# A graph network of four layers on one core: dense work spread over the passes, and biases, logits and spread as 128-row products

## Chip, cores and metric

One NeuronCore of one Trainium2 chip. The metric is the time of one execution in device microseconds (us), the median of several runs. The engines are TensorE (PE: matmul; PEld: its weight loads), VectorE (DVE), ScalarE (ACT), GpSimd (POOL) and SyncE (SP), which issues most plain DMAs; GpSimd issues the indirect ones (gathers and scatters of rows).

## What is computed

50,000 nodes with 256 features, 12,500 undirected links (25,000 directed edges) and a self loop on each node, sorted by destination. Four layers follow each other, each with a residual sum and a layer norm or a norm by the root mean square. Cut to what matters:

```
h  = prelu(hconv(x, W1, b1), a); x1 = norm(prelu(hconv(h, W2, b2) + x, a) + x)     # two mean-convolutions there and back: four hops
x2 = norm(gatv2(x1, W_s, b_s, W_r, b_r, a_w, a_b) + x1)                            # 8 heads of 32
x3 = rmsnorm(gat(x2, W, att) @ Wp + bp + x2)                                       # 4 heads of 32, then 128 -> 256
y  = norm(l2norm(relu(gat(x3, W, att) + bias)) + x3)                               # 4 heads of 64
```

In gatv2 a row's message is `x1 @ W_s + b_s`, and its logit is `leaky_relu(sent + received) . a_w + a_b` for each head; messages are summed with softmax weights over a node's edges.

## The kernel before

**Two kinds of work.** Nodes without links need no graph: for them every layer is a plain product. They are the *dense groups*, nd = 49 groups of 512 rows. Everything else is *link work*: the edges lie in ng = 50 link groups of 4 chunks of 127 edges (one row of 128 carries a segment over from the chunk before), and the link groups are gone through seven times. Pass p handles link group i as q = 50 p + i. Passes 0 to 3 are the four hops of the first layer (`hop0` to `hop3`: a product of gathered rows with a 0/1 matrix `sf`; its last row is copied into the next chunk's input by ScalarE, line 1316). Pass 3 also makes x1 and the table of the next layer: `x1a`, `x1b`, `sqv`, `sv`, `rs`, `sh`, `norm`, then `tp` (transposes of `res` into `xl_t`), `tab` (products with W_s), `r` (with W_r), `ez`, `ew`, `es`. Passes 4, 5 and 6 are the three attention layers: `zq`, `zl`, `lgt` (pass 4) or `sl`, `frs`, `logit`, `scan` (5, 6), then `max`, `spr`, `exp`, `vals`, `mine`, `lead`, `agg0` to `agg3` (products of line 1168, each followed on VectorE by `carry_row`, line 2032 to 2035), `merge` and the norm; pass 5 has `tz` and `wp` (product with Wp) besides.

**The dense groups.** Group d is fetched by `xin` (four indirect DMAs, line 2310, `x_in`), turned (`x`), and goes through `w1`, `w2`, `yb` (which writes `y1t`), the three products `y1r`, `l1` and `l2` that read `y1t`, `ta`, `t3`, `t3t`, `l3`, `hd`, `ud`, `ln` and `dst` (four indirect DMAs, line 2338). The small statistics of several groups are taken together, so group d ends five ticks (`sums`, `root`, `ratio`) after it began, and needs the groups behind it to have begun.

**The order of the work.** A planner written in the kernel (`Plan`, called by `schedule`) knows for each part an engine (T, S, V, G, Y for TensorE, ScalarE, VectorE, GpSimd, SyncE), a length in us, what it must come after, a rank, and for TensorE the PSUM bank. It puts the parts on the engines in the order of the earliest start; among those that can start within 0.1 us it takes the lowest rank. Link parts have rank q, dense parts (`dense_parts`) 1,000,000 and more. The orders are then fixed: each engine goes through its own list, and semaphores keep the data right.

**Where the biases of layers 2 and 3 are.** `xb` on GpSimd (line 2419) adds b_s (`bs_c`, centred) to x1 in pass 3 and the bias of layer 3 (`bc`) to x2 in pass 4, after `norm` and after `tp` has read the rows; SP's store `xst` waits for it (`l_xb`). The received part carries b_s as well (`br` = b_r + b_s).

**Logits of pass 4.** `lgt` multiplies by `awb`, 128 x 8, so its output lies on 8 partitions; ScalarE adds a_b and writes `lgt` on 8 partitions; `spr` multiplies per chunk once with `sm` (128 rows) and once with `lgt` (8 rows), both 16 columns wide (lines 1156 and 1157).

A product of f32 operands is two MATMUL instructions in the profile, a transpose is one.

Of the kernel before, what the change touches and what calls it, by code (L numbers as in the profile page):

```python
# [137 lines left out]
def dense_parts(plan, nd):  # L138
# [20 lines left out]
    for d in range(nd):  # L159
        add(("G", "xin", d), 5.2, [spots, ("T", "x0", d - 2), ("T", "x1", d - 2)], landing=2.5)  # L160
# [41 lines left out]
def schedule(nd, ng, raw):  # L202
# [56 lines left out]
    dense_parts(plan, nd)  # L259
# [8 lines left out]
    def put(part, length, after=(), **more):  # L268
        add(part, length, after, rank=float(part[2]), **more)
# [5 lines left out]
    for p in range(7):  # L275
# [9 lines left out]
        for i in range(ng):  # L285
# [90 lines left out]
            if p in (3, 4, 5):  # L376
                if p < 5:
                    put(("G", "xb", q), 2.5, here("Ttp0", "Ttp1"))
                put(("Y", "xst", q), 0.35, here("Snorm" if p == 5 else "Gxb"), landing=3.0)
# [9 lines left out]
                for k in range(parts):  # L389
                    put(("T", f"tab{k}", q), {3: 1.85, 4: 1.2, 5: 1.0}[p], here("Stp0", "Stp1"), bank="ring", emptied=here(f"{te}tab{k}"))  # L390
# [11 lines left out]
            if p >= HOPS:  # L402
# [5 lines left out]
                if p == HOPS:  # L408
# [6 lines left out]
                    put(("T", "lgt", q), 1.8, here("Vzl"), bank="ring", emptied=here("Slgt"))  # L415
# [10 lines left out]
                put(("T", "spr", q), 1.8 if p == HOPS else 1.0, here("Vmax", "Sselm"), bank="ring", emptied=here("Vspr"))  # L426
# [36 lines left out]
def build_program(nc, a, out):  # L463
# [52 lines left out]
    with ctx:  # L516
# [42 lines left out]
        bs_c = sb("bs_c", [P, FEAT])  # L559
# [6 lines left out]
        awb = sb("awb", [P, 2, heads1])  # L566
# [47 lines left out]
        with ExitStack() as tmp:  # L614
# [14 lines left out]
            bs_raw = tb("bs_raw", [P, FEAT])  # L629
# [25 lines left out]
            for i in range(1, bits):  # L655
# [29 lines left out]
            (seg, src_r, raw_r, last_r, inv_r, open_r, other_r, total_r, host_r, own_r, out_r, want_r) = (  # L685
                tb(f"row_{t}", [lanes, half, P]) for t in ("seg", "src", "raw", "last", "inv", "open", "other", "total", "host", "own", "out", "want"))
# [4 lines left out]
            pull_a, pull_b = reused(dst_f, 0), reused(dst_f, 1)  # L691
            steps_x, step_x, host_x = reused(dst_x, 0), reused(dst_x, 1), reused(src_x, 0)
# [35 lines left out]
        l_mo = sb("l_mo", [P, 2, 8, K])  # L728
        l_ss = sb("l_ss", [P, 2, 4, K])
# [1933 lines left out]
```

## Time and profile before

| | |
|---|---|
| median of 3 runs | 6217.73 us (6206.28 to 6221.13) |
| profiled execution, its own time | 6221.89 us |
| its span, first to last instruction | 6219.6 us |
| instructions | 78807 |
| granted TensorE clock, mean (1.0 is 2.4 GHz) | 0.802 |
| busy: PE, DVE, ACT, POOL | 72%, 62%, 49%, 55% of the span |
| HBM | 565.74 MB read, 340.13 MB written |

"Busy" is the union of the instructions of one engine. In the rows, `out<-in` are the program's names for the tiles, L1168 is line 1168 of the kernel, "idle before" is the time the engine stood still just before, and behind the arrow is what ended it. A group's mean is in ns, everything else in us. The clock of a stretch is a mean over its two levels, 0.5 (1.2 GHz) and 1.0 (2.4 GHz).

### The profile page before, as it was taken

Reading aid. Unit: us, or ns where it says so; the run is one execution under the profiler, and the core shown is the slowest. Engines: PE = TensorE matmul, PEld = TensorE weight load, DVE = VectorE, ACT = ScalarE, POOL = GpSimd, SP = SyncE. Lnnn points to the kernel's source line nnn. Section 1 sums busy time; section 2 is a strip of 40 time slices with the busy share of each in tenths; the row PEclk is TensorE's granted clock in tenths of the full one; section 3 lists DMA queues with packets and bytes.
Section 4 is the critical chain, followed back from the end, with each engine's and each line's share of the span. In section 5 each row is a group of like instructions: output and inputs, shape, how many; then the busy total and the mean of one; then the engine's idle time right before and its main releaser. Section 6 shows DMA issues by size and latency. Waiting matters only on the chain. (4 is left out here: it accounts for less than half of the span.)

```text
span 6219.6 us, 78807 instructions
## 1 busy us (share of the span) xinstructions
PE 4454.8 (72%) x19370; PEld 3243.1 (52%) x19370; DVE 3877.3 (62%) x10667; ACT 3048.2 (49%) x8955; POOL 3404.8 (55%) x2982
## 2 busy tenths in 40 slices
PE   0243336668988788888888889888878988655554
PEld 0111113445655556667766667666667777543443
DVE  8422112224555557778877677877777777587786
ACT  0132223334567766666665454555545545355555
POOL 1566764553346555666664565666533334266675
PEclk9555558889999989999999888888889989755555
DMA  1476533223345544555543444444334444344443
GB/s 37 152 240 217 196 111 95 92 94 117 109 138 172 174 154 165 179 175 175 172 170 120 145 160 158 159 157 159 120 119 148 148 145 149 117 147 147 146 148 101
DMA packets 360218, 905.76 MB, mean 146 GB/s; under 512 B 69943, under 2 KB 144159, under 8 KB 359770
## 3 DMA queue, kind: packets, MB, share of 16 engines
q1 hardware_dynamic: 249578, 626.47, 29.4%
q0 software_dynamic: 110192, 274.25, 15.0%
q8 instruction: 166, 2.72, 0.2%
q14 instruction: 282, 2.31, 0.1%
HBM read 565.74 MB, written 340.13 MB: 146 GB/s over the span
## 5 line engine op out<-in xcount | busy, mean ns | idle before, releaser
L1059 PE MATMUL psum<-got,sf 128*128 128x256 f32 x1600 | 644.7, 492 | 693.7 <-issue 437.1
L2310 POOL DMA_INDIRECT got<-hop,end_i x600 | 633.5, 1056 | 703.9 <-PE psum L1059 422.8
L2310 POOL DMA_INDIRECT got<-tab,end_i x600 | 686.8, 1145 | 393.4 <-PE psum L1168 225.9
L1059 PEld LDWEIGHTS psum<-got,sf 128*128 128x128 f32 x1600 | 322.5, 230 | 973.3 <-issue 764.3
L1168 PE MATMUL psum<-got,sf 128*128 128x264 f32 (+2 forms) x1200 | 485.2, 496 | 382.4 <-DVE got L2035 287.5
L1316 ACT COPY got<-psum 1x256 f32<-1x256 f32 x796 | 281.1, 353 | 641.7 <-remote 310.2
L1168 PEld LDWEIGHTS psum<-got,sf 128*128 128x128 f32 x1200 | 243.4, 245 | 503.7 <-DVE got L2035 341.9
L1961 DVE TENSOR_TENSOR res<-psum,own 128x512 f32<-128x512 f32 x300 | 206.3, 688 | 428.0 <-issue 147.5
L1302 ACT CAST sf<-s 128x512 f32<-128x512 uint8 x350 | 215.0, 615 | 506.6 <-DVE s L1950 219.2
L1206 ACT ACTIVATE squares<-res,l_sv 128x256 f32<-128x256 f32 x600 | 297.1, 496 | 242.4 <-DVE l_sv L1936 203.2
L1354 ACT ACTIVATE res<-res,l_mo 128x256 f32<-128x256 f32 x600 | 310.6, 588 | 133.9 <-DVE l_mo L1924 133.3
L1194 ACT COPY xl_t<-psum 128x512 f32<-128x512 f32 x400 | 217.9, 584 | 249.7 <-remote 130.0
L1320 ACT ACTIVATE res<-res,invc 128x256 f32<-128x256 f32 x600 | 270.8, 498 | 114.9 <-DVE res L1961 62.3
L987 PE MATMUL psum<-xl_t,w 128*128 128x512 f32 x400 | 212.0, 679 | 119.8 <-ACT xl_t L1194 108.3
L965 PE MATMUL psum<-ident,res 128*128 128x128 f32 x1600 | 240.7, 299 | 78.9 <-ACT res L1354 32.5
L2310 POOL DMA_INDIRECT x_in<-in_x,didx x196 | 208.6, 1064 | 130.6 <-PE psum L965 73.1
L2390 POOL TENSOR_TENSOR l_mo<-l_mo,power 128x4 f32<-128x4 f32 x150 | 170.7, 1138 | 198.6 <-DVE l_mo L1992 197.0
L2423 POOL DMA_INDIRECT out<-res,out_i x200 | 206.6, 1033 | 124.6 <-ACT res L1354 68.5
L965 PEld LDWEIGHTS psum<-ident,res 128*128 128x128 f32 x1600 | 201.6, 154 | 139.5 <-issue 44.9
L2310 POOL DMA_INDIRECT own<-in_x,own_i x200 | 202.8, 1014 | 130.5 <-issue 74.0
L2338 POOL DMA_INDIRECT out<-hd,didx x196 | 202.0, 1031 | 128.8 <-ACT hd L1267 72.7
L2310 POOL DMA_INDIRECT got<-in_x,src_i x200 | 202.5, 1012 | 61.5 <-issue 59.8
(508 smaller groups left out, 12981.8 us busy)
## 6 DMA issues: line engine op xcount, KB each, us to landing
own<-hop SPq DMA_DIRECT2D x150, 512.0 KB
x_t<-res SPq DMA_DIRECT2D x150, 512.0 KB
xo<-x_t SPq DMA_DIRECT2D x150, 512.0 KB
hop<-res SPq DMA_DIRECT2D x100, 512.0 KB
tab<-tab SPq DMA_DIRECT2D x50, 536.0 KB
own<-tab SPq DMA_DIRECT2D x50, 536.0 KB
r_t<-rec_b SPq DMA_DIRECT2D x50, 528.0 KB
rec_b<-r_t SPq DMA_DIRECT2D x50, 528.0 KB
```

What stands on the lines that cost most here:

```text
L965: i = T.transpose(o[:, k * P:(k + 1) * P], src[:, k, c * P:(c + 1) * P], ident[:])
L987: i = T.matmul(o, w1[:, c, f * P:(f + 1) * P], rows_t[:, c, :], start=(c == 0), stop=(c == 1))
L1059: T.matmul(o, sf_of(q)[:, k * P:(k + 1) * P], got_of(q)[:, k * FEAT:(k + 1) * FEAT], start=(p < 3), stop=True).then_inc(at("l_agg"), 1)
L1168: T.matmul(bank(3 + k % 2)[:, 0:g.ext], sf_[:, k * P:(k + 1) * P], got_of(q)[:, k * g.width:k * g.width + g.ext], start=True, stop=True).t ...
L1194: S.copy(dst, filled_bank(eng, name, q)[:, 0:dst.shape[1]]).then_inc(at("s_out"), 1)
L1206: i = S.activation(squares[:, k, :], src[:, k, :], ACT.Square, bias=bias, scale=scale, accum_out=acc[:, k:k + 1])
L1302: S.copy(sf_of(q), s8_of(q)[:, 0:ROWS]).then_inc(at("l_sf"), 1)
L1316: S.copy(got_of(to)[0:1, c * FEAT:(c + 1) * FEAT], bank(3 + h // 2)[0:1, (h % 2) * FEAT:(h % 2 + 1) * FEAT]).then_inc(at("l_carry"), 1)
L1320: m = S.mul(res_of(q)[:, k, :], res_of(q)[:, k, :], invc[:, k, i:i + 1])
L1354: m = S.activation(res_of(q)[:, k, :], res_of(q)[:, k, :], ACT.Identity, bias=l_mo[:, par, 7, k:k + 1], scale=l_mo[:, par, 6, k:k + 1])
L2310: eng.indirect_dma_start(out=dst, out_offset=None, in_=table, in_offset=bass.IndirectOffsetOnAxis(ap=idx, axis=0), bounds_check=rows_ - 1, ...
L2423: eng.indirect_dma_start(out=out, out_offset=bass.IndirectOffsetOnAxis(ap=out_i[:, k, i:i + 1], axis=0), in_=res_of(q)[:, k, :], in_offset ...
```

## The change

1. `dense_parts` gets ng, and `xin` of group d may not be planned before the gather of link group 50 + 300 d // 49 (50 is the first of pass 1, 343 that of the last dense group, in pass 6).
2. `xb` is gone from passes 3 and 4. `tab` of pass 3 begins each 256 columns with a product of the identity with b_s (`bs`), `wp` of pass 5 with one of the identity and `bc`. `br` is b_r alone. `xst` waits for `norm`.
3. `awb` has 128 columns, `lgt` 128 partitions, and the second product of `spr` reads all 128 rows. a_b is added from `ab_0`, zero beyond the 8 heads.
4. The planner's lengths: `tab` of pass 3 1.85 to 2.28, `wp` 1.05 to 1.48, `lgt` 1.8 to 1.1, `spr` of pass 4 1.8 to 1.1.
5. Small tiles are cut to what is used (`l_mo`, `l_ss`), and four row tiles of the preparation lie in other scratch tiles.

```diff
-def dense_parts(plan, nd):
+def dense_parts(plan, nd, ng):
...
-        add(("G", "xin", d), 5.2, [spots, ("T", "x0", d - 2), ("T", "x1", d - 2)], landing=2.5)
+        add(("G", "xin", d), 5.2, [spots, ("G", "gather", ng + 6 * ng * d // nd), ("T", "x0", d - 2), ("T", "x1", d - 2)], landing=2.5)
...
-                    put(("T", f"wp{h}", q), 1.05, here("Stz"), bank="ring", emptied=here(f"Vwp{h}"))
+                    put(("T", f"wp{h}", q), 1.48, here("Stz"), bank="ring", emptied=here(f"Vwp{h}"))
...
-                if p < 5:
-                    put(("G", "xb", q), 2.5, here("Ttp0", "Ttp1"))
-                put(("Y", "xst", q), 0.35, here("Snorm" if p == 5 else "Gxb"), landing=3.0)
+                put(("Y", "xst", q), 0.35, here("Snorm"), landing=3.0)
...
-                    put(("T", "lgt", q), 1.8, here("Vzl"), bank="ring", emptied=here("Slgt"))
+                    put(("T", "lgt", q), 1.1, here("Vzl"), bank="ring", emptied=here("Slgt"))
...
-        def half_product(eng, name, q, h, rows_t, w, width=FEAT):
+        def half_product(eng, name, q, h, rows_t, w, width=FEAT, bias=None):
...
+                if bias is not None:
+                    T.matmul(here, ident[:], bias[:], start=True, stop=False)
                 for c in range(2):
-                    i = T.matmul(here, rows_t[:, c, k * P:(k + 1) * P], w[:, c, :], start=(c == 0), stop=(c == 1))
+                    i = T.matmul(here, rows_t[:, c, k * P:(k + 1) * P], w[:, c, :], start=(c == 0 and bias is None), stop=(c == 1))
...
-                    m = T.matmul(o[0:g.heads, :], awb[:, c, :], z[:, par, c * ROWS:(c + 1) * ROWS], start=(c == 0), stop=(c == 1))
+                    m = T.matmul(o, awb[:, c, :], z[:, par, c * ROWS:(c + 1) * ROWS], start=(c == 0), stop=(c == 1))
...
-                        m = T.matmul(o[:, k * w:(k + 1) * w], lgt[0:g.heads, par, k * P:(k + 1) * P], ident[0:g.heads, 0:w], start=False, stop=True)
+                        m = T.matmul(o[:, k * w:(k + 1) * w], lgt[:, par, k * P:(k + 1) * P], ident[:, 0:w], start=False, stop=True)
...
-                    m = T.matmul(here, zt[:, k * P:(k + 1) * P], wp[:], start=True, stop=True)
+                    T.matmul(here, ident[:], bc[:], start=True, stop=False)
+                    m = T.matmul(here, zt[:, k * P:(k + 1) * P], wp[:], start=False, stop=True)
...
-                S.activation(lgt[0:heads1, par, :], o[0:heads1, :], ACT.Identity, bias=ab[0:heads1, 0:1]).then_inc(at("s_out"), 1)
+                S.activation(lgt[:, par, :], o, ACT.Identity, bias=ab_0[:, 0:1]).then_inc(at("s_out"), 1)
...
-            elif name == "xb":
-
-                eng.wait_ge(at("l_ln"), ln_of(q) + 1)
-                eng.wait_ge(at("t_fill"), max(fill_no["tp0", q], fill_no["tp1", q]) + 1)
-                G.tensor_tensor(res_of(q), res_of(q), over((bs_c if p == 3 else bc)[:], K), ALU.add).then_inc(at("l_xb"), 1)
...
-                    eng.wait_ge(at("l_xb"), q - stop_a + 1)
+                    eng.wait_ge(at("l_ln"), ln_of(q) + 1)
```

## Rows read from the trace of the kernel before

**Rows 1.** The page of the whole span: busy time of each engine, and the slices.
```profile
PE 4454.8 (72%) x19370; PEld 3243.1 (52%) x19370; DVE 3877.3 (62%) x10667; ACT 3048.2 (49%) x8955; POOL 3404.8 (55%) x2982
...
PE   0243336668988788888888889888878988655554
...
PEclk9555558889999989999999888888889989755555
```

**Rows 2.** Passes 1 to 6: length, busy us of PE, PEld, DVE, ACT, POOL, clock, DMA.
```profile
888.00:1755.00 867.00, 651.20 (x2423) 426.33 (x2423) 294.86 (x604) 352.39 (x840) 386.91 (x388) 0.88 0.32 100
1755.00:2365.00 610.00, 496.53 (x1945) 347.62 (x1944) 345.86 (x996) 431.41 (x1385) 346.72 (x341) 0.92 0.51 164
2365.00:3421.00 1056.00, 903.55 (x3951) 711.46 (x3950) 831.55 (x1765) 643.33 (x1803) 645.33 (x457) 0.94 0.49 166
3421.00:4498.00 1077.00, 938.62 (x5000) 709.53 (x4999) 826.06 (x2389) 561.34 (x1570) 651.38 (x461) 0.85 0.46 150
4498.00:5398.00 900.00, 752.54 (x4001) 618.96 (x3999) 647.44 (x2301) 440.90 (x1357) 327.69 (x310) 0.89 0.43 138
5398.00:6220.00 822.00, 453.10 (x1600) 315.79 (x1600) 622.53 (x1900) 436.77 (x1550) 543.26 (x500) 0.51 0.45 139
```

**Rows 3.** Passes 1, 2, 3 and 5, instructions on `y1t` alone (PE, PEld, DVE, ACT).
```profile
888.00:1755.00 867.00, 43.64 (x200) 35.19 (x200) 21.81 (x32) 7.45 (x11) 0.88 0.32 100
1755.00:2365.00 610.00, 155.37 (x697) 126.47 (x698) 73.17 (x107) 25.26 (x36) 0.92 0.51 164
2365.00:3421.00 1056.00, 118.02 (x528) 95.54 (x527) 54.74 (x78) 18.62 (x26) 0.94 0.49 166
...
4498.00:5398.00 900.00, 66.83 (x269) 50.69 (x267) 24.61 (x36) 8.66 (x12) 0.89 0.43 138
```

**Rows 4.** Group of pass 6: busy us, mean ns, idle before it and what ended that.
```profile
L1168 PE MATMUL psum<-got,sf 128*128 128x260 f32 x400 | 238.8, 700 | 266.8 <-DVE got L2035 263.8 <-issue 3.1
```

**Rows 5.** GpSimd's lines 2310 and 2338: duration min/median/max in ns, first and last start.
```profile
L2310 POOL DMA_INDIRECT x_in<-in_x,didx x196: 992/999/2962, 1401.0 to 4771.7; - x196
...
L2338 POOL DMA_INDIRECT out<-hd,didx x196: 967/992/2057, 1712.8 to 5328.1; - x196
```

**Rows 6.** Groups of pass 2 (1755 to 2365 us): the link work on three engines.
```profile
L2310 POOL DMA_INDIRECT got<-hop,end_i x201 | 205.4, 1022 | 228.6 <-PE psum L1059 107.4 <-issue 53.4 <-DMA hop<-tab 37.8
L1059 PE MATMUL psum<-got,sf 128*128 128x256 f32 x400 | 137.6, 428 | 109.9 <-ACT got L1316 51.7 <-issue 50.8 <-remote 3.6
...
L1961 DVE TENSOR_TENSOR res<-psum,own 128x512 f32<-128x512 f32 x100 | 68.8, 688 | 30.0 <-remote 12.1 <-issue 9.7 <-ACT got L1316 3.8
```

**Rows 7.** The first part of pass 1, before any dense work, columns as in rows 2.
```profile
888.00:1256.00 368.00, 218.07 (x738) 133.88 (x739) 82.82 (x146) 115.00 (x250) 199.32 (x200) 0.80 0.30 95
```

**Rows 8.** List of waits of the whole span: what waited for what, us, times, longest.
```profile
POOL res L2419 <- PE psum L965: 201.3, 61, 8.1
```

**Rows 9.** Timeline of VectorE and GpSimd around one `xb` of pass 3.
```profile
2907.41 3.18 DVE L1933 SCALAR_TENSOR_TENSOR res<-res,xo 128x256 f32<-128x256 f32 x1
...
2907.92 2.38 POOL L2419 TENSOR_TENSOR res<-res,bs_c 128x1024 f32<-128x1024 f32 x1
```

**Rows 10.** Timeline of TensorE: `spr` and `lgt` of pass 4, `wp` and `frs` of pass 5.
```profile
3701.84 0.29 PE L1156 MATMUL psum<-rec_b,sm 128*128 128x16 f32 x2
...
3704.32 0.66 PE L965 MATMUL psum<-ident,res 128*128 128x128 f32 x4
...
3601.60 1.88 PE L1124 MATMUL psum<-z,awb 128*8 128x512 f32 x4
...
4809.64 1.89 PE L1178 MATMUL psum<-wp,lgt 128*128 128x256 f32 x8
4811.36 0.39 PE L1168 MATMUL psum<-got,sf 128*128 128x132 f32 x2
...
4812.03 0.96 PE L1133 MATMUL psum<-own,sm 128*128 128x8 f32 x8
4812.84 0.47 PE L1168 MATMUL psum<-got,sf 128*128 128x132 f32 x2
```

More of the change, by code:

```diff
@@ L258, in schedule @@
     chunk = {p: ("T", "hop3") if p < HOPS else ("T", "agg3") for p in range(7)}
-    dense_parts(plan, nd)
+    dense_parts(plan, nd, ng)
     def emptied(q, bank):
@@ L389, in schedule @@
                 for k in range(parts):
-                    put(("T", f"tab{k}", q), {3: 1.85, 4: 1.2, 5: 1.0}[p], here("Stp0", "Stp1"), bank="ring", emptied=here(f"{te}tab{k}"))
+                    put(("T", f"tab{k}", q), {3: 2.28, 4: 1.2, 5: 1.0}[p], here("Stp0", "Stp1"), bank="ring", emptied=here(f"{te}tab{k}"))
                     put((te, f"tab{k}", q), {3: 0.6, 4: 0.6, 5: 0.4}[p], here(f"Ttab{k}") + (here("Gones") if i == 0 and p == 4 else []) + gone(b, {3: [("Y", "tst"), ("V", "ez")], 4: [("Y", "tst")], 5: [("Y", "tst")]}))
@@ L425, in schedule @@
                 put(("V", "max", q), 0.65 if p == HOPS else 0.35, here("Tmax") + early("T", "spr") + early("V", "spr"))
-                put(("T", "spr", q), 1.8 if p == HOPS else 1.0, here("Vmax", "Sselm"), bank="ring", emptied=here("Vspr"))
+                put(("T", "spr", q), 1.1 if p == HOPS else 1.0, here("Vmax", "Sselm"), bank="ring", emptied=here("Vspr"))
                 put(("V", "spr", q), 0.75, here("Tspr", "Vmax") + early("S", "exp"))
@@ L558, in build_program @@
         nb2 = sb("nb2", [P, 2])
-        bs_c = sb("bs_c", [P, FEAT])
+        bs = sb("bs", [P, FEAT])
         bc = sb("bc", [P, FEAT])
@@ L628, in build_program @@
             b1_bc = tb("b1_bc", [P, 2, P])
-            bs_raw = tb("bs_raw", [P, FEAT])
+            bs_c = tb("bs_c", [P, FEAT])
             bp_raw = tb("bp_raw", [P, FEAT])
@@ L684, in build_program @@
             zeros = tb("zeros", [lanes, half * P])
-            (seg, src_r, raw_r, last_r, inv_r, open_r, other_r, total_r, host_r, own_r, out_r, want_r) = (
-                tb(f"row_{t}", [lanes, half, P]) for t in ("seg", "src", "raw", "last", "inv", "open", "other", "total", "host", "own", "out", "want"))
+            (seg, src_r, raw_r, inv_r, open_r, other_r, total_r, own_r) = (
+                tb(f"row_{t}", [lanes, half, P]) for t in ("seg", "src", "raw", "inv", "open", "other", "total", "own"))
             def reused(t, s):
@@ L691, in build_program @@
             pull_a, pull_b = reused(dst_f, 0), reused(dst_f, 1)
+            host_r, last_r = reused(dist[:, 1, :], 0), reused(dist[:, 1, :], 1)
+            out_r, want_r = reused(flag[:, 2, :], 0), reused(flag[:, 2, :], 1)
             steps_x, step_x, host_x = reused(dst_x, 0), reused(dst_x, 1), reused(src_x, 0)
@@ L1081, in tensor_link @@
                 if p == 3:
-                    half_product(eng, name, q, h, rows_t, ws)
+                    half_product(eng, name, q, h, rows_t, ws, bias=bs)
                 elif p == 4:
@@ L1353, in scalar_link @@
                 for k in range(K):
-                    m = S.activation(res_of(q)[:, k, :], res_of(q)[:, k, :], ACT.Identity, bias=l_mo[:, par, 7, k:k + 1], scale=l_mo[:, par, 6, k:k + 1])
+                    m = S.activation(res_of(q)[:, k, :], res_of(q)[:, k, :], ACT.Identity, bias=l_mo[:, par, 2, k:k + 1], scale=l_mo[:, par, 1, k:k + 1])
                 m.then_inc(at("l_ln"), 1)
@@ L1456, in vector_prep @@
             V.memset(t3w[:], 0.0)
+            V.memset(ab_0[:], 0.0)
             V.memset(awb[:], 0.0)
-            V.tensor_tensor(br[:], br[:], bs_raw[:], ALU.add)
             done(V.memset(t3b[:], 0.0))
@@ L1492, in vector_prep @@
             V.tensor_tensor(bc[:], bank(2)[:, 0:FEAT], bp_raw[:], ALU.add)
-            V.tensor_copy(bs_c[:], bs_raw[:])
+            V.tensor_copy(bs_c[:], bs[:])
             V.tensor_copy(wp[:], wp_raw[:])
@@ L1685, in vector_rows @@
                 done(V.tensor_tensor(open_r[:, :, 1:P], rl[:, :, 1:P, 1], rl[:, :, 0:P - 1, 1], ALU.not_equal))
-                V.tensor_tensor(last_r[:], dst, after, ALU.not_equal)
+                V.tensor_tensor(last_r, dst, after, ALU.not_equal)
                 V.tensor_tensor_scan(flat(total_r), flat(other_r), flat(other_r), 0.0, ALU.add, ALU.max)
@@ L2480, in sync_prep @@
             load(a_raw[:], spread_row(a["L0_gnn_a"], 1))
-            load(bs_raw[:], spread_row(a["L1_gnn_b_s"].rearrange(hk_row), FEAT))
+            load(bs[:], spread_row(a["L1_gnn_b_s"].rearrange(hk_row), FEAT))
             load(br[:], spread_row(a["L1_gnn_b_r"].rearrange(hk_row), FEAT))
```

20 lines of the change are left out of this document (11 added, 9 removed).

## The prediction

> **What bounds the kernel now.** I read the page first: TensorE is busy 72% of the span, VectorE 62%, GpSimd 55%, ScalarE 49%, and no engine is the limit of the whole [rows 1]. The slices say why: TensorE is near 90% from slice 9 to 34 and at 50 to 60% in the last six, where the granted clock also drops to half, while VectorE stays high to the end. So the passes must be read one by one, by the table of stretches [rows 2]. Its boundaries are where the first of each pass's 200 gathers into `got` starts. Passes are numbered 0 to 6, as `p` in the code; the stretch before 888 us holds the preparation and pass 0, which the change doesn't load.
>
> In passes 3, 4 and 5 TensorE is busy 86, 87 and 84% of the time, with VectorE at 79, 77 and 72%. TensorE is their limit, and VectorE close behind. Pass 2 is 81% TensorE, but most of that is dense work. In pass 6 VectorE leads (76%), TensorE has 55% at clock 0.51, which is its lower level, 1.2 GHz. The list of waits gives that pass its shape: TensorE waits 264 us for the one-row VectorE product that carries a segment from chunk to chunk [rows 4]. It is a chain of TensorE, VectorE, TensorE, four times per group.
>
> How many dense groups each pass holds, I read from the products that use `y1t`: 40 TensorE instructions per group (8 transposes, 16 for `l1`, 16 for `l2`), so passes 1 to 6 hold 5.0, 17.4, 13.2, 6.7, 6.7 and 0 [rows 3] (pass 4 has the 269 of pass 5, pass 6 none); the sum is 49. The planner crowds the dense groups into passes 2 and 3 and starves them later: the last input is fetched at 4772 us, its output leaves at 5328 us, 556 us later [rows 5].
>
> The chain of work that ended last covers only the last 60 us, the drain of pass 6; it prices nothing of the edits and I use it no further.
>
> **The price of one dense group.** In pass 2 TensorE's 496.5 us less 137.6 us of hop products are 358.9 us for 17.4 groups: 20.6 us each. On VectorE 345.9 - 68.8 = 277.1 us, 15.9 us each [rows 2, 6]. On GpSimd a group is eight indirect DMAs; the 201 gathers of pass 2 took 205 us and 53 us of issue gaps before them, 1.3 us each [rows 6].
>
> **Edit 1, the gates.** Group d may be fetched only after gather 50 + 300d/49. Before, the plan fetched it where GpSimd was free. The gate is a due time of the planner alone; no instruction waits on it, only the order on the engines changes. Nothing opens earlier. Pass 1 keeps its groups: the fetches began at 1401 us, late in pass 1, because GpSimd was full of `ends` fetches, and that stays. By the gates 9 groups are open by the end of pass 1 and 8 more in each later pass. With the 5 done in pass 1 and the usual lag, passes 2 to 6 then hold about 11, 8, 8, 8 and 9.
> Pass 2 loses 6.4 groups: 496.5 - 6.4 x 20.6 = 365 us of TensorE. At a busy share of 0.80, as now, 456 us, so -154. The ends: -210, where GpSimd's 288 indirect DMAs x 1.3 = 375 us and some stalls are the floor; and -100, if the pass becomes like the start of pass 1, which without dense work had a granted clock of 0.80 and TensorE at 59% [rows 7].
> Pass 6 gains 9 groups: VectorE 622.5 + 9 x 15.9 = 766 us. Its share is 0.76 now; dense parts fill the waits, and they may lift the clock, which halves what a carry step spends in TensorE (700 ns now [rows 4]). I take 0.85, near the highest share of any pass: 901 us, so +79, and +15 for a tail that runs past the last link group. The ends are +20 (the work fits into the 200 idle us) and +280 (rival B).
>
> **Edit 2, biases by products.** The GpSimd additions `xb` of passes 3 and 4 go: 100 of about 2.4 us [rows 9], plus 201 us of waiting for `tp` in front of them [rows 8]; behind them stood `ew`, the gathers and the dense DMAs. SP's store `xst` now waits for `norm` alone, so the loads queued behind it go out sooner. Where an `xb` ran beside a VectorE instruction that reads two tensors from SBUF, that instruction was held: a product whose like takes 0.42 us (median of line 1933 over the span) took 3.18 us while `xb` ran, and went on as it ended [rows 9]. So `xb` cost VectorE between 0 and 50 x 2.4 = 120 us in each of passes 3 and 4. I take half, and as these two passes are TensorE's, it shows as a higher TensorE share (0.90 for 0.86 and 0.87), not as time by itself.
> In their place come four identity products of 256 columns per group in pass 3 (`tab`) and four in pass 5 (`wp`). The eight `wp` instructions of now took 1.72 us from 4809.64 to 4811.36 [rows 10]; an added product is two such instructions, so 1.72 us per group, 86 us per pass. The planner counts 0.43 us per half instead of 0.86.
>
> **Edit 3, spread and logits over 128 partitions** (pass 4). The 16 instructions of `spr` alternate between 128-row and 8-row weights and took 2.48 us (3701.84 to 4.32); eight all of 128 rows in `frs` took 0.81 us (4812.03 to 12.84), so 16 take 1.62. Saved 0.86 us. Over 50 groups 43 us at full clock [rows 10]; the ends are 0 and, as the clock in the pass was 0.85, 60. `lgt` took 1.88 us for its 2048 columns with 8 outputs, `wp` 1.89 us for as many with 128: nothing saved, nothing lost.
> The Trainium skill (TensorE: Matmul & The Clock Gate, section LDWEIGHTS) says that a load's time goes by its columns, not by the rows it contracts. By that the 8-row product costs what the 128-row one does and nothing of this is saved: the forecast would be 6165 by that page, an estimate. The rows above show pairs at 0.32 us against 0.20 us, so here something else than the load itself costs, and I keep the row.
>
> **Sum**, against this execution's own 6221.9 us.
> Pass 2: -154.
> Pass 3: TensorE 903.6 - 5.2 x 20.6 + 86 = 882 us, / 0.90 = 981: -75. (Ends 0 and -140.)
> Pass 4: 938.6 + 1.3 x 20.6 - 43 = 922, / 0.90 = 1025: -52, and -15 as less of it runs at 1.2 GHz. (Ends -10 and -140.)
> Pass 5: 752.5 + 1.3 x 20.6 + 86 = 865, / 0.86 (0.84 now, the added streams close gaps) = 1006: +106. (Ends +20 and +130.)
> Pass 6 and tail: +94.
> The rest (smaller scratch tiles, reused rows, one 128x1 copy, a larger memset) is under 1 us in a preparation of 197 us.
> Together -96: 6126. The median of the runs is 4 us under the profiled execution, so **6122**.
>
> **Rivals.**
> A, forecast, 0.42: own range 6040 to 6190.
> B, slower, 0.20: the drain. If pass 6 keeps its VectorE share of 0.757, 766 us of work take 1011 us, +189. And the last group opens at gather 343 of 349, some 175 us before the end (7 groups at 822/50 = 16.4 us, and a drain of 60), while the last one needed 556 us from fetch to output when starved [rows 5]. A quarter of the missing 381 us seen as a tail is +94. Instead of +94 the two are then +283: total 6315, 6311 against the median (with half of it 6406). It decides once pass 6 and tail together grow by more than 190 us. For it: dense parts rank last everywhere. Against it: when the link work thins out, nothing starves them.
> C, shares stay, 0.18: the relief of VectorE and the fuller stream buy nothing. Pass 3: 882/0.856 = 1030, -26; pass 4: 922/0.8715 = 1058, -19; pass 5: 865/0.836 = 1035, +135; total with -154 and +94: +30, 6248. The bias products, moved from an engine with idle time to the one that bounds, then eat what the spreading gave. For it: GpSimd at 36 to 61% was no limit in any of these passes.
> D, better, 0.17: pass 2 falls to its floor (-210), pass 6 takes its groups in idle time (+30): -210 - 75 - 67 + 106 + 30 = -216, 6002. For it: 200 idle us on VectorE there, and pass 1, whose mean clock of 0.88 [rows 2] against 0.80 in its first part [rows 7] shows that it rose when dense work came.
> E, 0.03: anything else.
>
> **Numbers.** A measurement of this kernel tells about 0.3% (19 us) from no change. Faster: nearly all of A, all of D, a little of C: 0.58. Same: edges of A and C: 0.10. Slower: 0.32. The range goes from beyond D to B with a short tail: 5960 to 6300.
>
> **What would show it.** The products of `y1t` per pass: 440, 320, 320, 320, 360 for passes 2 to 6. Pass 2 near 456 us. No row `res<-res,bs_c`. The longest `res<-res,xo` products of VectorE in pass 3 gone except beside `ew`. `spr` at about 1.6 us. Pass 5 longer by about 100 us at a TensorE share of 0.86 or more: if it doesn't grow, the bias products were hidden and I mis-sized them. Clock in pass 6 clearly above 0.51. The last dense output within some 20 us of the last link output; if it is 100 us behind, B holds.

## The result, and the profile after

The changed kernel takes 6309.2 us (median of 10 runs) against 6206.6 us for the kernel before on the same chip (10 runs): ratio 1.0175, 95% interval 1.0148 to 1.0202. It is **1.75% slower**; the forecast was 1.5% faster, and the time lies 9 us above the range. The median of the kernel before differs between chips and sessions (6154 to 6224 us here), so each experiment is judged by its ratio to the kernel before, taken beside it on the same chip; the length of a pass in a single profile is good to some 10 us, passes 0 and 1 only to 40.

The page of the changed kernel: span, busy time and clock slices.
```profile
span 6324.4 us, 80198 instructions
PE 4529.9 (72%) x20170; PEld 3348.5 (53%) x20170; DVE 3741.4 (59%) x10668; ACT 3061.6 (48%) x8955; POOL 3196.7 (51%) x2882
...
PE   0343336659987778989967888886989997666664
...
PEclk9555558879998779999988988896999998666676
```
The 800 TensorE instructions more are the 400 identity products. VectorE, which lost no instruction, is busy 136 us less than in [rows 1]. That is the relief from `xb`: edit 2 alone takes 136 us from VectorE's busy time, the gates alone 4. The clock in the last slices is up from 5 to 6 or 7 tenths.

The stretches of passes 1 to 6, columns as in [rows 2].
```profile
878.00:1758.00 880.00, 646.47 (x2425) 423.74 (x2426) 295.22 (x604) 352.51 (x841) 387.02 (x388) 0.88 0.31 99
1758.00:2275.00 517.00, 401.62 (x1433) 266.59 (x1431) 259.20 (x701) 349.05 (x1086) 288.74 (x285) 0.84 0.56 181
2275.00:3307.00 1032.00, 889.28 (x3904) 713.32 (x3904) 654.99 (x1515) 576.15 (x1541) 467.66 (x367) 0.92 0.48 164
3307.00:4382.00 1075.00, 884.01 (x5104) 708.20 (x5104) 801.86 (x2458) 578.41 (x1632) 529.53 (x419) 0.87 0.46 151
4382.00:5313.00 931.00, 827.04 (x4469) 682.81 (x4470) 648.63 (x2238) 426.01 (x1294) 343.80 (x314) 0.93 0.42 134
5313.00:6324.00 1011.00, 622.65 (x2381) 440.67 (x2379) 773.10 (x2436) 597.43 (x2112) 676.25 (x584) 0.66 0.40 124
```
Against [rows 2], with the forecast in brackets: pass 2 -93 (-154), pass 3 -24 (-75), pass 4 -2 (-67), pass 5 +31 (+106), pass 6 and tail +190 (+94). Passes 0 and 1 give +3, and all together +105, where the sum was -96.

Products on `y1t` in passes 2 and 6 (PE, PEld, DVE, ACT), as in [rows 3].
```profile
1758.00:2275.00 517.00, 109.39 (x480) 89.60 (x480) 48.70 (x70) 16.40 (x24) 0.84 0.56 181
...
5313.00:6324.00 1011.00, 89.35 (x336) 70.66 (x336) 32.58 (x48) 11.37 (x16) 0.66 0.40 124
```
At 40 instructions per group, passes 2 to 6 hold 12, 8, 8, 7.6 and 8.4 dense groups. They went where the forecast put them (11, 8, 8, 8, 9), and the work is near what it worked out: TensorE 889, 884 and 827 us in passes 3 to 5 (882, 922, 865), VectorE 773 in pass 6 (766). The lengths are not. With "share" for the busy time of an engine divided by the length of the pass, the shares came out at 0.86, 0.82 and 0.89 where 0.90, 0.90 and 0.86 were taken, and pass 6 kept VectorE's 0.765 where 0.85 was taken.

Timeline of TensorE, `spr` of pass 4, and the group of pass 6 that answers to [rows 4].
```profile
3712.20 0.29 PE L1159 MATMUL psum<-rec_b,sm 128*128 128x16 f32 x2
...
3713.90 0.47 PE L1120 MATMUL psum<-sm,rec_b 128*128 128x128 f32 x2
```
```profile
L1171 PE MATMUL psum<-got,sf 128*128 128x260 f32 x400 | 198.0, 590 | 189.0 <-DVE got L2040 174.5 <-issue 13.8 <-ACT t3t L1198 0.5
```
`spr` fell from 2.48 to 1.70 us (1.62 was forecast). In pass 6 the carry product became shorter (590 ns for 700) and TensorE waits less for VectorE, and yet the pass is 23% longer.

### The profile page after: what moved, and what is told of

It is laid out like the page before. It is cut to its first block and busy times, and to the rows that moved or that the text cites. A ratio compares the mean times of both kernels' runs of the same rounds, so it can differ in the third digit from the quotient of the medians.

```text
span 6324.4 us, 80198 instructions
## 1 busy us (share of the span) xinstructions
PE 4529.9 (72%) x20170; PEld 3348.5 (53%) x20170; DVE 3741.4 (59%) x10668; ACT 3061.6 (48%) x8955; POOL 3196.7 (51%) x2882
## 5 line engine op out<-in xcount | busy, mean ns | idle before, releaser
L1062 PE MATMUL psum<-got,sf 128*128 128x256 f32 x1600 | 667.2, 507 | 647.6 <-issue 423.4
L1171 PE MATMUL psum<-got,sf 128*128 128x264 f32 (+2 forms) x1200 | 434.7, 450 | 287.0 <-DVE got L2040 184.7
L2423 POOL DMA_INDIRECT out<-res,out_i x200 | 238.3, 1192 | 104.8 <-issue 58.4
L2400 POOL TENSOR_TENSOR l_ss<-l_ss,power 128x4 f32<-128x4 f32 x50 | 58.5, 1170 | 358.8 <-DVE l_ss L2217 358.6
```

Source lines behind the costliest of these rows:

```text
L1062: T.matmul(o, sf_of(q)[:, k * P:(k + 1) * P], got_of(q)[:, k * FEAT:(k + 1) * FEAT], start=(p < 3), stop=True).then_inc(at("l_agg"), 1)
L1171: T.matmul(bank(3 + k % 2)[:, 0:g.ext], sf_[:, k * P:(k + 1) * P], got_of(q)[:, k * g.width:k * g.width + g.ext], start=True, stop=True).t ...
L2423: eng.indirect_dma_start(out=out, out_offset=bass.IndirectOffsetOnAxis(ap=out_i[:, k, i:i + 1], axis=0), in_=res_of(q)[:, k, :], in_offset ...
```

## The experiments

The kernels ask three things in turn: which edit costs, whether it costs by its instructions or by the order that the planner makes of its lengths, and what dense work costs in pass 6. All of them keep edit 5 (the smaller tiles), which was never run by itself. The first four split the change, one chip for all.

**Gates alone.** Edits 2 and 3 are taken back, lengths too.
```diff
-(the biases by products, the 128-row logits and spread, their planner lengths)
+        add(("G", "xin", d), 5.2, [spots, ("G", "gather", ng + 6 * ng * d // nd), ...
```


> The gates alone (edit 1); biases by xb and 8-row spread as before, and the small tiles as after. Theory G (the gates cost: in pass 6 nine dense groups cost about 21 us each, more than the 17 us that each saved in pass 2): pass 6 about 1000 us as in the changed kernel, pass 2 about 515, total 6290 to 6330. Theory P (the bias products cost, the gates are neutral or gain): total 6100 to 6180, with pass 5 below 910 us.


Ratio 1.0084 (1.0057 to 1.0111). Passes 2 to 6: 512, 983, 1100, 868, 1026 us. Passes 2 and 6 are as theory G had them; the total, some 6260 us on the scale of the first chip, lies between the two theories.

**Edits 2 and 3, no gates.**
```diff
-[spots, ("G", "gather", ng + 6 * ng * d // nd), ("T", "x0", d - 2), ("T", "x1", d - 2)]
+[spots, ("T", "x0", d - 2), ("T", "x1", d - 2)]
```


> Edits 2 and 3 without the gates: the plan fetches dense groups as before. Theory G: pass 6 back at about 820 us, total 6150 to 6210, since xb's removal and the shorter spread pay for the 172 us of added TensorE stream. Theory P: 6290 to 6350, passes 3 and 5 each about 90 us longer than before.


1.0094 (1.0063 to 1.0125). Pass 6 is back at 818 us, and yet the kernel is slower, which theory G didn't expect; passes 3 and 5 are 11 us shorter and 27 longer, not 90 longer as theory P had it. The two factors multiply to 1.018, the whole change: neither part alone is the cause.

**Edit 3 alone**, with its lengths.


> Edit 3 alone: spread and logits over 128 partitions. By the rows of spr (0.86 us saved per group, TensorE as the limit of pass 4) pass 4 is 43 us shorter, total about 6165. By the rule that a load goes by its columns alone, nothing: 6207. If VectorE's carry chain sets pass 4, less than 15 us.


1.0124 (1.0083 to 1.0166): slower, although each `spr` is 0.8 us shorter. This fits none of the three expectations; pass 4 is 1143 us, 67 longer than before.

**The whole change with the gates ending a pass earlier.**
```diff
-("G", "gather", ng + 6 * ng * d // nd)
+("G", "gather", ng + 5 * ng * d // nd)
```


> The changed kernel with the gates spread over passes 1 to 5 (the last dense group opens at gather 294 instead of 343). Theory G: pass 6 falls from 1011 us to about 840, the nine groups cost 17 to 20 us each in the passes before it: total 6270 to 6310, little better than the changed kernel. If instead pass 6 is special (its chain is hurt by every dense block), the total falls to 6200 or below.


1.0043 (1.0018 to 1.0067), pass 6 at 894 us for 1012. The time falls between the two theories (some 6233 us on the scale of the first chip). By the products on `y1t`, 2.4 dense groups still run in pass 6 where 8.4 did. So the same work costs less when it stands earlier.

**Instructions or lengths?** Edit 3 has two parts: other instructions, and lengths of 1.1 us for `lgt` and `spr` where the planner had 1.8. Edit 2 is priced alone and with its products left out. Four kernels on one chip.
The first has the instructions of edit 3 and the lengths of before:
```diff
-                    put(("T", "lgt", q), 1.1, here("Vzl"), bank="ring", emptied=here("Slgt"))
+                    put(("T", "lgt", q), 1.8, here("Vzl"), bank="ring", emptied=here("Slgt"))
```
and `spr` likewise. The second is the reverse: no instruction of the three edits, only 1.8 to 1.1 for `lgt` and `spr`. The third is edit 2 alone. The fourth is edit 2 without its products, so that the two biases are left out, with the lengths of `tab` and `wp` as before:
```diff
-                    T.matmul(here, ident[:], bias[:], start=True, stop=False)
...
-                    T.matmul(here, ident[:], bc[:], start=True, stop=False)
```


> The instructions of edit 3 alone (logits on 128 partitions, spread over 128 rows), but the planner's lengths of lgt and spr of pass 4 stay 1.8 us, so that the order on the engines is the one of the kernel before. Theory L (the shorter lengths put more dense groups into pass 4, and that cost edit 3 its 1.24%): same as before or faster, ratio 0.993 to 1.001, 6 or 7 dense groups in pass 4, the pass some 20 to 40 us shorter than before's. Rival I (the instructions themselves cost: the 128-partition lgt activation, the longer memset, PSUM): slower by about 1% again, pass 4 near 1140 us although its order is the old one.

> No instruction of edits 1 to 3; only the planner's lengths of lgt and spr of pass 4 are 1.1 us instead of 1.8. Theory L: slower by about 1.2 to 1.6%, with 9 to 10 dense groups in pass 4 and pass 4 at 1130 us or more. Rival I: same as before within 0.3%. If both this and the run of the instructions alone are within 0.3%, the two only cost together, or the cut tiles do.

> Edit 2 alone (no xb, bias products in tab of pass 3 and wp of pass 5). The earlier runs leave edits 2+3 at 1.0094 and edit 3 at 1.0124, so by difference edit 2 is at 0.997. Theory: 0.995 to 1.002; TensorE's work grows by 86 us in pass 3 and in pass 5, VectorE's falls by over 100 us in pass 3, pass 3 stays within 20 us, pass 5 is 20 to 60 us longer, pass 4 some 20 to 50 shorter. Rival (the products are paid in full, 172 us less a relief of at most 70): 1.015 or more.

> xb is gone and nothing stands in its place: the two biases are left out of x1's table product and of x2, and the planner's lengths of tab and wp are those of before. Against the run of edit 2 alone this prices the 400 identity products; against before it prices the relief from xb. Theory: 0.975 to 0.985 of before, that is 60 to 100 us of relief and 172 us of TensorE work of which about half shows as time. Rival (GpSimd's xb was hidden): within 0.5% of before, and the bias products then hidden too.


The instructions of edit 3: 0.9973 (0.9950 to 0.9997). The lengths alone: 1.0149 (1.0119 to 1.0179). Their product is 1.0122, edit 3's 1.0124. So two numbers in the planner, with no work changed, cost 1.5%. Edit 2 alone: 0.9941 (0.9920 to 0.9963), a gain a little beyond the theory's range. Without its products: 0.9779 (0.9751 to 0.9807), in the range; so taking `xb` away is worth 2.2% (137 us), and the identity products cost 0.9941 / 0.9779 = 1.0166, 103 us of the 172 us that they stream. Both prices hold a change of order, since a part is gone from the planner's list in one and two lengths differ in the other. The planner, which knows nothing of `xb` slowing VectorE, puts the kernel without its products at 5532 us in its own times and the kernel before at 5566; how much of the 137 us is relief of VectorE and how much is order and a freer GpSimd list, no run separates.

Pass 4 of three of these kernels, columns as in [rows 2]: lengths alone, edit 3's instructions alone, edit 2 alone.
```profile
3430.00:4619.00 1189.00, 1005.99 (x5254) 763.70 (x5253) 892.24 (x2538) 604.44 (x1732) 669.70 (x485) 0.85 0.42 139
```
```profile
3407.00:4457.00 1050.00, 859.29 (x4996) 698.68 (x4995) 843.01 (x2386) 555.99 (x1570) 647.24 (x461) 0.88 0.47 154
```
```profile
3402.00:4397.00 995.00, 916.39 (x5103) 708.36 (x5102) 798.07 (x2457) 575.39 (x1629) 531.25 (x418) 0.91 0.51 164
```
With the short lengths pass 4 has 254 TensorE instructions more than before (x5000 in [rows 2]) and is 112 us longer, at the same clock; at 88 per dense group that is about three groups more, 3 x 20.6 = 62 us of it, and pass 5 gets back only 17. (The execution profiled here is the slowest of its four, 22 us above their median.) The other two kernels have the order of before or nearly, and are 27 and 82 us shorter there: the 8-row products gone in one, `xb` in the other.

**The order, beside the number of dense groups.** With the gates it is fixed in which pass a dense group is fetched. Four kernels on one chip: all of the change with lengths 1.8; the same without gates; that one with two identity products in front of each carry product of pass 6; and gates ending a pass earlier. The added products of the third stand ahead of the wait for the carried row, which moves down behind them:
```diff
+                if p == 6:
+                    for _ in range(2):
+                        T.matmul(bank(3 + k % 2)[:, 264:512], ident[:], sf_[:, 0:248], start=True, stop=True)
+                eng.wait_ge(at("g_v"), K * j + k + 1)
```


> The whole change, but the planner's lengths of lgt and spr of pass 4 are 1.8 us as before. The factors measured so far are gates 1.0084, lengths 1.0149, edit 2 0.9941, instructions of edit 3 0.9973. Theory M (the lengths cost by the order they make inside the link work, gates or not): 1.0084 x 0.9941 x 0.9973 = 0.9998, range 0.996 to 1.004, with pass 3 or 4 some 50 to 90 us shorter than in the changed kernel. Rival D (the lengths only cost because they draw 3 more dense groups into pass 4; with the gates the dense groups are fixed): 1.015 to 1.019, as the whole change.

> Edits 2 and 3 with the planner's lengths of lgt and spr of before, and no gates. If the factors multiply: 0.9941 x 0.9973 = 0.9914, range 0.988 to 0.995, pass 6 at 820 us. Rival (order is a lottery, the two do not add): anywhere between 0.995 and 1.010.

> The kernel of the run with edits 2 and 3 and old lengths, and in pass 6 two products of the identity with 248 columns in front of the wait of each carry product, into columns that nobody reads. They stream while TensorE waits 1.3 us for VectorE. Theory C (pass 6 is long because its clock is at the lower level, 0.51): the clock of pass 6 rises to 0.8 or more, the mean of the carry product's instructions falls from 700 to under 500 ns, pass 6 falls from 820 to 700 to 760 us, ratio 0.975 to 0.985. Rival W (VectorE's and GpSimd's own work sets pass 6, at a share of 0.76): clock rises, but pass 6 stays within 25 us. Rival B (the extra products get in front of the chain): pass 6 grows by over 20 us. This also prices what dense work in pass 6 could give: if the pass gains nothing from a raised clock, 16 us of VectorE per dense group has nothing to set against it.

> The whole change with gates spread over passes 2 to 6's beginning (ng + 5 ng d / nd, pass 6 gets only what is left) and the planner's lengths of lgt and spr of before. The same gates with the short lengths gave 1.0043, with pass 6 at 894 us for 0 fetched and some unfinished dense groups. Theory M: 1.0043 / 1.0149 = 0.990. Rival D: 1.002 to 1.006.


The whole change with old lengths: 1.0042 (1.0013 to 1.0071), from 1.0175. The product of the factors was 0.9998 and theory M's range 0.996 to 1.004, so it is missed by a hair, on the slow side: the factors do not quite multiply. The rival, that the lengths cost only by drawing dense groups, forecast no gain at all and falls: 8 groups are fetched in pass 4 either way, and it takes 956 us instead of 1074. But not all of these 118 us are order, since 5.8 groups go through their `y1t` products in pass 4 instead of 8.0, and 2.2 x 20.6 = 45 us of work has moved on to passes 5 and 6, which are 11 and 17 us longer. Without gates: 0.9889 (0.9852 to 0.9925), as multiplied. Gates a pass earlier: 0.9980 (0.9958 to 1.0001), a miss for both theories, nearer to the rival D than to M. Set against 1.0043 it is the same order effect, at 0.6% instead of 1.5%; against 0.9889 it says again that gates cost.

The warm-up: 0.9989 (0.9966 to 1.0011), that is 1% slower than the same kernel without. The table of stretches over 5330 to 6130 us and the groups of 5450 to 6100 us, first without and then with the extra products:
```profile
5330.00:6130.00 800.00, 454.03 (x1593) 317.19 (x1592) 620.76 (x1894) 431.33 (x1536) 530.91 (x491) 0.51 0.45 140
...
L1171 PE MATMUL psum<-got,sf 128*128 128x260 f32 x332 | 199.0, 703 | 224.3 <-DVE got L2040 219.8 <-issue 4.6
```
```profile
5330.00:6130.00 800.00, 574.09 (x2252) 450.49 (x2253) 584.17 (x1773) 403.51 (x1420) 530.81 (x459) 0.71 0.42 132
...
L1172 PE MATMUL psum<-sf,ident 128*128 128x248 f32 x613 | 236.0, 525 | 0.0
L1174 PE MATMUL psum<-got,sf 128*128 128x260 f32 x306 | 139.5, 551 | 152.1 <-DVE got L2043 152.1
```
The clock rose from 0.51 to 0.71 and the carry product fell from 703 to 551 ns, and pass 6 grew from 824 to 895 us: rival B. Four more instructions in front of each of the 200 carry products, 0.385 us each by their count (236 us for 613), made the pass 71 us longer: they cost that much more than the higher clock gave. Filling these waits in this way pays nothing out.

**A good order and a bad one, and what a dense group costs in pass 6.** Four kernels on one chip. Two are the kernel of ratio 0.9889 with `lgt` and `spr` at 1.8 and 1.4, and at 1.9 and 1.8 us. Two are the whole change, with less work in dense groups 41 to 48.
On TensorE one half of the contraction is left out in `w1`, `w2`, `l1`, `l2` and `l3` of these groups, on VectorE `h`, `ux`, `yb`, `ta`, `t3`, `hd` and `ud` work on a quarter of their columns:
```diff
-                for c in range(2):
+                for c in range(cs):
...
+            n = FEAT // 4 if d >= 41 else FEAT
```
with `cs` 1 for d >= 41.


> Edits 2 and 3 without gates, as in the run of ratio 0.9889, but the planner's lengths of lgt and spr are 1.8 and 1.4 instead of 1.8 and 1.8. No instruction differs, only the order. In the planner's own times pass 4 takes 969 us instead of 910, and the whole 5676 instead of 5614. Theory P (the plan's own length of pass 4 tells what the order is worth): pass 4 at 1010 to 1100 us on the chip, ratio 1.000 to 1.010. Rival (what matters is how near the lengths are to the measured 1.9 and 1.7 us; 1.4 is nearer to it than 1.1): at most 0.993.

> The same kernel with lengths 1.9 and 1.8: pass 4 takes 888 us in the planner's own times, the whole 5610. Theory P: pass 4 at 935 to 955 us on the chip, ratio 0.985 to 0.991. Rival (the order of 1.8 and 1.8 is a lucky one, and any other costs): 1.000 or more.


1.0035 (1.0012 to 1.0057) and **0.9829** (0.9789 to 0.9868), pass 4 at 1039 and 921 us, the second a little better than theory P's 0.985 and 935 us. Both rivals fall: 1.4 is nearer to the measured 1.7 than 1.1 was and is still bad, and 1.9 with 1.8 costs nothing. Whether it is better than 1.8 with 1.8 (0.9889, 0.9852 to 0.9925) isn't clear of the noise. The second of the two is the fastest kernel of the study that leaves nothing out, 1.7% under the kernel before.

What goes with it is the time that the planner itself gives pass 4, from first gather to first gather. The last column counts the dense groups that ran in pass 4, by their `y1t` products at 40 a group:
```
gates  edits 2, 3   lgt  spr   plan, pass 4   chip, pass 4   groups
no     yes          1.9  1.8            888            921      6.6
no     yes          1.8  1.8            910            955      8.0
no     yes          1.8  1.4            969           1039      8.2
no     yes          1.1  1.1            995           1110     10.2
yes    yes          1.8  1.8            908            956      5.8
yes    yes          1.1  1.1            977           1074      8.0
no     no           1.8  1.8            921           1077      6.7
no     no           1.1  1.1            972           1189      9.4
```
Among kernels with the same instructions the plan ranks them right each time. The chip makes the difference between the best and the worst of each kind 1.7 to 2.2 times as large (between neighbours 1.4 to 2.7 times). Between kinds it doesn't rank: 921 and 910 in the plan are 1077 and 955 on the chip. A longer pass 4 also holds more dense groups in most rows, so order and amount of work go together there; the second and third row tell them apart, with 0.2 groups (4 us) more and 84 us longer. The planner picks greedily, so a shorter length can give it a longer plan; the plan shows that by itself. TensorE's lists between two groups of pass 4 (name/group, from the carry product `agg0` of one to the one two groups on; dN are dense parts), first 1.9 and 1.8, then 1.8 and 1.4:
```
agg0/0 max/1 l10/d38 agg1/0 spr/1 agg2/0 tp0/-1 tp1/-1 lgt/2 tab0/-1 agg3/0 tab1/-1 zq0/3 zq1/3
agg0/1 max/2 w10/d39 agg1/1 spr/2 tp0/0 tp1/0 agg2/1 lgt/3 tab0/0 tab1/0 agg3/1 max/3 zq0/4 zq1/4
```
```
agg0/0 tp1/-2 max/1 agg1/0 tab0/-2 tab1/-2 agg2/0 spr/1 tp0/-1 tp1/-1 agg3/0 zq1/2 tab0/-1 tab1/-1 zq0/3
agg0/1 zq1/3 agg1/1 lgt/2 agg2/1 tp0/0 tp1/0 agg3/1 lgt/3 tab0/0 tab1/0 max/2 l11/d38 max/3 spr/2 spr/3 w11/d39 l31/d36 tp0/1 tp1/1
```
The good list keeps nearly one pattern from group to group, with each `spr` inside the carry chain (`agg0` to `agg3`) of the group before. The bad one bunches `max/2 ... max/3 spr/2 spr/3` between two chains, where the next group's chain has to wait for it. In the whole lists of pass 4, 46 of the 50 `spr` lie inside a chain in the good order and 33 in the bad one. The waits of pass 4 show where it comes out, good order first (what waited for what, us, times, longest):
```profile
POOL got L2315 <- PE psum L1171: 83.0, 24, 9.5
...
PE psum L1171 <- DVE got L2039: 45.9, 37, 6.8
```
```profile
POOL got L2315 <- PE psum L1171: 190.9, 33, 11.9
...
PE psum L1171 <- DVE got L2039: 76.1, 50, 7.2
```
The gather of a later group can't be issued until the carry products have let go of `got`: 191 us of such waits against 83. These waits go with the longer pass; no run takes them away by themselves.

> The whole change, but for the last eight dense groups (41 to 48, all fetched in pass 6) each dense product of TensorE leaves out one of its two halves of the contraction (w1, w2, l1, l2, l3): their outputs are not the reference's. Orders and VectorE's work are unchanged. It takes some 106 of the 212 us that these products are busy in pass 6. Theory V (pass 6 is as long as VectorE's work over a share of 0.76, whatever stands there): pass 6 at 990 to 1012 us, ratio within 0.3% of 1.0175. Theory T (a dense product in TensorE's list holds up the carry products behind it): pass 6 shorter by 70 to 106 us, ratio 1.000 to 1.007. Both: 30 to 60 us shorter.

> The whole change, but VectorE's instructions for the last eight dense groups work on a quarter of their columns (h, ux, yb, ta, t3, hd, ud): their outputs are not the reference's. Orders and TensorE's work are unchanged. It takes some 73 us of VectorE's 773 in pass 6. Theory V: pass 6 shorter by 73 to 96 us, ratio 1.002 to 1.006. Theory T: shorter by under 20 us. Both: 30 to 60 us.


1.0106 (1.0077 to 1.0134) and 1.0131 (1.0099 to 1.0164), against 1.0175. The first has a flaw: `w1` is shared with the link groups of pass 1 and was halved there too (pass 1 at 843 us), so its ratio counts for nothing, and only pass 6 is read: 987 us for 1012, with 61 us less on TensorE. The second: 1007 us, with 50 us less on VectorE. Its ratio is lower than its profile bears out (span 6333 us), so there too the pass is what I go by. Both pure theories fall, and so does the third (30 to 60 us shorter in each).

**GpSimd's part, and all three.**
Groups 41 to 48 are fetched and stored by one indirect DMA instead of four:
```diff
-                for k in range(K):
+                for k in range(dmas(d)):
```


> The whole change, but the last eight dense groups are fetched and stored with one indirect DMA each instead of four (three quarters of their rows are neither read nor written). It takes 48 DMAs of some 1.3 us, about 62 us, from GpSimd in pass 6, and changes nothing on TensorE and VectorE and no order. Halving the dense products took 62 us from TensorE there and made the pass 25 us shorter, thinning VectorE's dense work took 50 us and made it 5 us shorter. Theory G (what is left of the +190 us is GpSimd, which issues the gathers of the link groups and the dense DMAs in one list): pass 6 shorter by 40 to 62 us. Theory H (it is the hand-overs: each list is in order, and a dense part that waits for another engine holds up what stands behind it, whatever its length): shorter by under 15 us.

> All three thinnings of the last eight dense groups at once (TensorE's products halved, VectorE's instructions on a quarter of the columns, one DMA instead of four; the products of the link groups are whole here). It takes some 60 us from TensorE, 50 from VectorE and 62 from GpSimd in pass 6, half or more of what the dense groups add there. Theory H: pass 6 still at 950 us or more, against 822 without dense groups, that is, over two thirds of the +190 us stays though half of the work is gone. Theory W (work, on whichever engine is last): pass 6 at 900 to 930 us.


1.0147 (1.0103 to 1.0192), pass 6 at 998 us; and 1.0113 (1.0062 to 1.0164), pass 6 at 963 us. Pass 6 of the changed kernel with all three thinned:
```profile
5316.00:6279.00 963.00, 569.92 (x2111) 402.18 (x2109) 718.66 (x2429) 593.53 (x2104) 604.80 (x536) 0.61 0.38 123
```
Of what the dense groups add in pass 6 (TensorE 170 us, VectorE 151, GpSimd 133, by the table above against [rows 2]) this takes 53, 54 and 71 away: a third, a third and a half. It gives 49 of the 190 us, a quarter. -25, -5 and -14 for the parts add up to -44. GpSimd's part alone (14 us) is within what the theory of hand-overs gave it, and 963 us is on that theory's side of 950; but the rival's 900 to 930 us were reckoned with half of the work gone, and only GpSimd lost that much. So the cost is on no single engine, VectorE's busy time least of all, and over 70% of it stays with all hand-overs in place. That agrees with the theory that a dense part holds up what stands behind it in each list while it waits, but I never took a hand-over away by itself: how much of the 22 us per group is that, and how much is work, stays open.

## Why the prediction was wrong, by its steps

**Distribution and work: right.** The counts of `y1t`, the TensorE work of passes 3 to 5 within 5% and VectorE's in pass 6 within 1%.

**Pass 2, -154: got -93.** Two parts: it holds 12 groups, not 11, and at a clock of 0.84 instead of 0.92 each product is longer, so TensorE's work is 402 us and not 365; at a share of 0.78 that is 517 us. The share taken, 0.80 "as now", was 0.81 then and 0.78 after. Taking 5.4 groups away gave back 17 us each, not the 24 reckoned with. The end "-100" was near: its reason, that the pass becomes more like the link work alone of [rows 7] with a lower clock, fits the clock of 0.84, but no run tests it.

**Pass 6, +94: got +190. Failed step: VectorE's share of 0.85.** It stayed near the 0.757 of before, at 0.765, as rival B took it: 766 / 0.757 = 1012 us. The 0.85 was argued as "near the highest share of any pass", but that is TensorE's (0.87 in pass 4); VectorE's highest in [rows 2] is 0.79. I argued that dense parts fill the waits and raise the clock. They raised it (0.66) and shortened the carry products, and the warm-up experiment shows a pass that gets longer with both, when something stands in front of the chain. The second half of rival B, a tail of 94 us, did not come: the chain that ended last has two pieces, and the last dense output is issued 13 us after the last link output (columns: start, duration).
```profile
6313.60 0.30 issue
6313.90 0.97 POOL out L2343
```
So B's number for the pass came true and A was forecast in its place; B's own total (6311) is close to the measured one by luck, since its tail is absent and the misses of the other passes stand in for it. What holds the share down was argued by neither: the thinned kernels show that VectorE's work alone doesn't set the pass (50 us less of it gave 5 us), and leave the rest open.

**Pass 4, -67: got -2. Failed step: the new lengths were not costed at all.** The change's list has 1.8 to 1.1 for `lgt` and `spr`; I used them nowhere, though `lgt` by my own row takes 1.88 us and by the forecast would go on doing so. Undone, they give 118 us of pass 4 back (1074 to 956), some 45 us of it as work that moves to later passes, and 1.3% of the whole (1.0175 / 1.0042), about 82 us. Beside the share of pass 6 (96 us) this is the largest error of the sum. The prediction didn't ask the plan either. In the planner's own times the change makes passes 2 to 6 60 us shorter, 1, 56, 31 and 161 us longer, and the whole 5753 instead of 5566 us: the size is too large, but pass 4, pass 6 and the sign of the whole were there to be read.

**The share of 0.90 in passes 3 and 4.** With the old lengths pass 4 runs at 0.86; without gates too (0.89) it is near what was taken. Pass 3 got 0.862 and with no gates 0.91 (961 us of 1053), so with the gates the share is lower, though fewer dense groups run there (8 for 12.6): part of the -75 is lost there. No run shows why.

**Pass 5, +106: got +31.** A miss to the other side. TensorE's work came to 827 us and not 865, with 7.6 groups for 8 and a clock of 0.93 where 0.89 had been measured, and the share to 0.89 and not 0.86: 827 / 0.89 = 929 us. It hides 75 us of the errors above.

**Edit 2: mis-sized, so that a gain was booked as a cost.** By the forecast's terms edit 2 by itself is +85 us: pass 3 (903.6 + 86) / 0.90 = 1100 for 1056, pass 4 938.6 / 0.90 = 1043 for 1077, pass 5 (752.5 + 86) / 0.86 = 975 for 900. It measured -37 us (0.9941): passes 3, 4 and 5 -9, -82 and +41. The added streams took 50 and 66 us of TensorE's time in passes 3 and 5, not 86 each. The part of the mechanism that the rows show was right: VectorE's products beside `xb` got shorter. In the changed kernel's pass 3 (lines 1938 and 1933 are the same product):
```profile
L1938 DVE SCALAR_TENSOR_TENSOR res<-res,xo 128x256 f32<-128x256 f32 x200 | 93.7, 523 | 1.7
```
and in the kernel before
```profile
L1933 DVE SCALAR_TENSOR_TENSOR res<-res,xo 128x256 f32<-128x256 f32 x200 | 135.0, 729 | 1.7
```
VectorE's whole work in pass 3 fell by 101 us with edit 2 alone (831.6 to 730.6), near the upper end of 120 that I halved. In pass 4, where most of the gain came, it fell by 28 us only; the -82 us there are not explained by it.

**Edit 3: right on the instruction, too large in time.** 2.48 to 1.70 us each. Over the 50 groups the 16 instructions of `spr`, from start to start, took 139 us and then 99 with the instructions of edit 3 alone: 40 us less for the 43 forecast. TensorE's busy time in pass 4 fell by 79 us, the rest of it in instructions that the edit doesn't touch or only widens, at a clock of 0.88 for 0.85. But the pass got only 27 us shorter and the whole 0.27% (17 us), where the forecast had 43 / 0.90 + 15 = 63 us. The loads of the two kinds last equally long in the kernel before, over all of pass 4:
```profile
L1156 PEld LDWEIGHTS psum<-rec_b,sm 128*128 128x128 f32 x400 | 67.5, 206 | 13.1 <-DVE rec_b L2118 3.5 <-issue 3.1
L1157 PEld LDWEIGHTS psum<-ident,lgt 8*128 8x128 f32 x400 | 65.4, 204 | 5.8
```
The Trainium skill (TensorE: Matmul & The Clock Gate, section LDWEIGHTS) says that a load takes its time by its columns and not by the rows it contracts, and these rows agree. What changed is how closely the pairs follow each other: a new pair every 0.32 us with 8 and 128 rows in turn, every 0.22 us with 128 throughout, both at the full clock. So that nothing would be saved, as the forecast of 6165 us had it, doesn't follow from loads of equal length: 40 us of TensorE's time went. Why the pairs follow each other more slowly no run here tells.

**Gates.** Alone 1.0084, and on top of the other edits with the old lengths 1.0042 / 0.9889 = 1.0155. They cost in both settings.

## What to carry to other kernels

Where an order is planned from lengths, a changed length is a change of the program: work out the order that it makes and the planner's own time of each stage before and after, even where no instruction differs. Trust it between kernels of the same instructions only: with edits 2 and 3 and the old lengths the plan is 48 us longer than before, and the chip was 1.1% faster. Work moved out of a stage gives back by that stage's share, and costs in the new stage by that one's: look at what the receiving stage waits for, and take its share as it is unless something shows that waits can be filled. An in-order list with a chain through it has idle time that is not free.

## What was not expected of the hardware

GpSimd additions beside VectorE were not free, though GpSimd was never the busiest engine of passes 3 and 4: without the 100 additions of 2.4 us and without their replacement the whole was 137 us shorter (order included), and a VectorE product of 0.42 us took 3.18 us beside one of them [rows 9]. Weights of 8 and of 128 rows in turn made TensorE's small pairs follow each other every 0.32 us instead of 0.22, though the loads themselves last equally long (204 and 206 ns). And a higher granted clock (0.51 to 0.71) went with a longer stage (824 to 895 us).
